# A decoder layer on eight cores: self attention's value products with the operands exchanged

## The chip, the cores and the metric

One Trainium2 chip, all 8 cores, one program. Each core works on 4 of the 32 sequences and nothing passes between cores. The metric is the device time in microseconds (us) of the slowest core, as the median of several runs. On each core five engines run their own lists of instructions and meet at semaphores: TensorE (PE, with its weight loads shown apart as PEld), VectorE (DVE), ScalarE (ACT), GpSimd (POOL) and SyncE (SP), which issues most DMAs.

## The reference, cut to what matters

The layer is self attention, cross attention over a context of 1500 rows, and a mixture of experts, each followed by a layer norm. The change lies in self attention, which is grouped: 16 query heads share 4 groups of keys and values, the head's width is 8, a sequence has 56 rows.

```
def _L0_attn_ref(x, Wq, Wk, Wv, Wp, bp):
    q = jnp.einsum('btc,hdc->bthd', x, Wq)
    k = jnp.einsum('btc,gdc->btgd', x, Wk)
    v = jnp.einsum('btc,gdc->btgd', x, Wv)
    k = jnp.repeat(k, GROUP_SIZE, axis=2)
    v = jnp.repeat(v, GROUP_SIZE, axis=2)
    scores = jnp.einsum('bqhd,bkhd->bhqk', q, k) * scale
    scores = jnp.where(causal, scores, -jnp.inf)
    p = jax.nn.softmax(scores, axis=-1)
    out = jnp.einsum('bhqk,bkhd->bqhd', p, v)
    return out.reshape(b, t, c) @ Wp.T + bp
x = _layernorm(x + _L0_attn_ref(...))
x = _layernorm(x + _L0_xattn_ref(x, ctx_768, ...))
x = _layernorm(x + _L0_ffn_ref(...))
```

## The kernel before, in words

A core takes its 4 sequences as 2 pairs of 112 rows (PT = 112, p = 0 and 1). `schedule()` writes one list of work items by hand; every engine walks this list and runs the items for which it has a function, so the list is the order on each engine. Everything before the item ("scores", 0, 0) is the prologue.

Self attention of a pair p runs through these items. S0q and S0k make queries, keys and values. S1 with j = 0 to 3 makes scores with queries in the partitions, only for their row maxima, which VectorE reduces into `m_pl` (L857). S2 transposes those maxima and VectorE adds them into the queries. S3 with group g = 0 to 3 makes the scores again with keys in the partitions, and ScalarE takes the exponent of each group into `p_s[keys, g, (j, query)]` (L726). S4 multiplies with the values: one float32 matmul for a group, with the 112x32 values `v_s` as weights (8 values, and a column of ones that gives the sum) and 448 columns of `p_s` moving. The four groups write to four strips of 32 partitions. So the sums lie with heads in the partitions: ScalarE copies them to `m_pl` (L708), item O has TensorE transpose them in four pieces (L514), and VectorE then takes the reciprocal (L869) and scales (L871) into the rows `o_s`. S5 transposes `o_s`, ScalarE copies, S6 multiplies with the output weights, VectorE adds the residual (L877), and stats1, x1 do the layer norm with GpSimd's help (L1044, L1046). S7 and S8 turn the normed rows into the cross attention's queries.

Pair 0 does this at once. Pair 1's S0 to S2 lie between pair 0's items, and its S3, S4 and O lie between the twelve "max" items of the first sequence. Such an item is one matmul on TensorE (L604) into one of two banks and one reduction on VectorE (L904); after the twelfth, VectorE reduces once more (`negm`, L907), TensorE turns that into a row (mrow, L549), and the scores of cross attention begin (L625 to L627). The "fill" items are matmuls on zeros that nobody reads (L692). Pair 1's S5 to S8 come later, between the cross attention's steps.

PSUM banks of the items of a pair go in turn through two banks of a lane (`take`, `give`, `bank_of`): an item waits until the items before it in its lane have been read. `Bank = k % 2` with k the place of the item in its lane.

Of the kernel before, what the change touches and what calls it, by code (L numbers as in the profile page):

```python
# [6 lines left out]
ALU = mybir.AluOpType  # L7
# [53 lines left out]
def schedule():  # L61
# [19 lines left out]
    add(("fill", 3, 0), ("ct", 0, 0), ("S2", 0), ("S0k", 1), ("S3", 0, 0), ("S3", 0, 1), ("S0q", 1), ("S3", 0, 2),  # L81
        ("S3", 0, 3))
    groups("S1", 1, 0, 1)
    groups("S4", 0, 0, 1, 2, 3)
    add(("S1", 1, 2), ("fill", 2, 0), ("O", 0), ("S1", 1, 3), ("S5", 0), ("S6", 0), ("stats1", 0), ("S2", 1),
        ("prod_qk", 1), ("x1", 0), ("fill", 3, 0), ("S7", 0), ("S8", 0, 0), ("xq_lo", 0, 0), ("S8", 0, 1),
        ("xq_lo", 0, 1), ("w", 0), ("ct", 0, 1))

    between = {0: [("S3", 1, 0), ("ct", 0, 2)], 1: [("S3", 1, 1)], 2: [("prod_vo", 0)], 3: [("S3", 1, 2), ("v", 0, 0)],
               4: [("w", 1), ("S3", 1, 3)], 5: [("prod_vo", 1)], 6: [("S4", 1, 0), ("S4", 1, 1), ("S4", 1, 2), ("S4", 1, 3)],  # L90
               7: [("v", 0, 1)], 8: [("O", 1), ("w", 2)], 9: [("ct", 1, 0)], 10: [("w", 3)], 11: [("v", 0, 2), ("fill", 2, 2)]}
    for k in range(MAXES):
# [70 lines left out]

OF_PAIR = ("S0q", "S0k", "S1", "S2", "S3", "O", "S5", "S6", "S7", "S8")
OF_FIRST = ("mrow", "Y", "X2T", "logits")
# [16 lines left out]
def bass_decoder_layer(nc, x_t, x_n, ctx_n, ctx_t, s_w, s_wp_t, s_bias, x_wqk, x_wvo, gate_w, w_all, consts, out):  # L182
    with ExitStack() as ctx:
# [15 lines left out]
        def sems(names):  # L199
# [239 lines left out]
        def _(pe):  # L439
# [56 lines left out]
            def S4(item, p, g):  # L496

                freed(pe, ("S3", p, g))
                if p == 1 and g == 0:
                    take(item)  # L500
                ins = mm(sums_bank(p)[32 * g:32 * g + 32, 0:SJ * PT], v_s[p][:, g, :], p_s[0:PT, g, :],
                         start=True, stop=True, skip_group_check=True)
                if g == SG - 1:
                    ins.then_inc(lane_full[1] if p else s4_full, 1)

            def O(item, p):

                bank = take(item)
                if p:
                    freed(pe, ("S4", 1, 0))  # L510
                else:
                    pe.wait_ge(ou_set, 1)
                for j in range(SJ):
                    ins = nc.tensor.transpose(bank[0:PT, j * 128:(j + 1) * 128], m_pl[p][:, j, 0:PT], ident[:, :])  # L514
                give(item, ins)

            def S5(item, p):
                bank = take(item)
                freed(pe, ("O", p))
                give(item, nc.tensor.transpose(bank[:, 0:PT], o_s[p][:, :], ident[0:PT, 0:PT]))  # L520
# [166 lines left out]
            def fill(item, count, stage):  # L687
# [3 lines left out]
                for _ in range(count):  # L691
                    mm(ps_b[0][:, 1, :] if stage else ps_a[0][:, :], warm[:, 0:128], warm[:, :], start=True, stop=True)  # L692

            stages = {"S0q": S0q, "S0k": S0k, "S1": S1, "S2": S2, "S3": S3, "S4": S4, "O": O, "S5": S5, "S6": S6, "S7": S7,
                      "S8": S8, "mrow": mrow, "Y": Y, "X2T": X2T, "logits": logits, "prod_qk": prod_qk,
                      "prod_vo": prod_vo, "max": maxima, "scores": scores, "sums": sums, "gu": gu, "turn": turn_hid,
# [7 lines left out]
        def _(act):  # L704
# [16 lines left out]
            def S3(item, p, g):  # L721
                full(act, item)
                if p == 1 and g == 0:
# [3 lines left out]
                    .then_inc(free(item), 1)  # L727

            def S4(item, p, g):

                if g == SG - 1:
                    if p:
                        full(act, ("S4", 1, 0))
                    else:
                        act.wait_ge(s4_full, 1)
# [77 lines left out]
            def split_hid(item, j):  # L813
# [18 lines left out]
        def _(dve):  # L832
# [332 lines left out]
```

## Time and profile before

| what | value |
|---|---|
| median of 3 runs | 163.85 us (163.25 to 164.33) |
| the profiled execution's own time | 162.68 us |
| its span on the slowest core (core 3) | 160.9 us |
| spans of the 8 cores | 158.5 to 160.9 us |
| mean granted TensorE clock, by core | 0.967 to 0.996 |
| PE, PEld, DVE, ACT, POOL busy on core 3 | 88%, 65%, 70%, 56%, 38% |
| chain that ended last, by engine | PE 59%, DVE 26%, DMA 4%, issue 4%, POOL 3%, ACT 2% |

The span runs from the first to the last instruction on a core; 1.8 us of the run's time lie outside it. Busy time of TensorE is the union of modelled matmuls, which overlap in the pipeline: the distance between two starts says more than a duration. All rows below are of core 3 unless they name another.

### The profile page before, as it was taken

What the parts mean: (1) busy time and instruction counts of PE and PEld (TensorE: products, weight loads), DVE (VectorE), ACT (ScalarE), POOL (GpSimd) and SP (SyncE); (2) the same over time, 40 slices, a digit from 0 to 9 for tenths busy, and PEclk for the clock granted to TensorE, in tenths of its full rate; (3) what the DMA queues carried; (4) which work ended last, traced back from release to release, by engine and by line L of the source; (5) the groups of instructions that cost most, each with busy time, mean ns of one, the idle gap of its engine ahead of it and who ended that gap; (6) DMA issues with size and microseconds to landing.
All of it is one profiled execution on the core that took longest, in us unless ns stands there. A gap on an engine that the chain in (4) does not pass through costs nothing.

```text
span 160.9 us, 2253 instructions; the slowest of 8 cores (158.5 to 160.9 us)
## 1 busy us (share of the span) xinstructions
PE 141.2 (88%) x759; PEld 105.3 (65%) x759; DVE 111.9 (70%) x231; ACT 89.3 (56%) x157; POOL 61.6 (38%) x68
## 2 busy tenths in 40 slices
PE   6698888897897799998899999999799997999960
PEld 2174636663564587886678878798587775867840
DVE  6457564768189948389997898749747597788552
ACT  3031521885597067879587776676758723444420
POOL 7014003499989421754573802623460001401001
PEclk9999999999999789999999999999999999999998
DMA  6899620055565601310430001300000000000000
GB/s 117 187 222 231 162 78 0 0 144 145 147 112 182 194 5 48 94 52 4 110 128 2 0 0 17 130 0 0 0 4 0 0 0 2 0 2 4 14 0 14
DMA packets 4819, 10.26 MB, mean 64 GB/s; under 512 B 676, under 2 KB 2900, under 8 KB 4808
## 3 DMA queue, kind: packets, MB, share of 16 engines
q1 hardware_dynamic: 4520, 9.68, 23.0%
q10 hardware_dynamic: 288, 0.45, 1.5%
q8 instruction: 6, 0.10, 0.3%
q14 instruction: 5, 0.04, 0.1%
HBM read 10.01 MB, written 0.11 MB: 63 GB/s over the span
## 4 chain that ended last, share of the span: by engine, by line
PE 59%; DVE 26%; DMA 4%; issue 4%; POOL 3%; ACT 2%; POOLq 0%; SPq 0%; DVEq 0%
DVE mx L904 6%; DVE p_lo L912 6%; PE ps_a L604 6%; PE ps_u L640 5%; PE ps_u L642 4%; PE ps_u L641 4%; PE ps_b L625 4%; PE ps_b L626 4%; PE ps_b L627 4%; DMA sw<-in_s_w 4%; DVE r_ln L927 3%; PE ps_b L683 2%; PE ps_a L658 2%; PE ps_a L660 2%; PE ps_a L659 2%
## 5 line engine op out<-in xcount | busy, mean ns | idle before, releaser
L904 DVE TENSOR_REDUCE mx<-ps_a 112x1 f32<-112x500 f32 x48 | 31.1, 672 | 12.9 <-PE ps_a L604 12.7
L912 DVE TENSOR_TENSOR p_lo<-p_whole,p_hi 125x896 fp32r<-125x896 f32 x24 | 32.2, 1346 | 5.5 <-ACT p_whole L798 5.5
L796 ACT ACTIVATE p_hi<-ps_b 125x896 fp32r<-125x896 f32 x24 | 22.1, 920 | 23.3 <-PE ps_b L627 23.1
L604 PE MATMUL ps_a<-ct_hi,xq_hi 96*112 96x500 f32 x48 | 18.7, 416 | 4.1 <-DVE mx L904 3.2
L798 ACT ACTIVATE p_whole<-ps_b 125x896 f32<-125x896 f32 x24 | 21.9, 913 | 0.0
L1070 POOL TENSOR_TENSOR v_lo<-v_raw,v_hi 125x384 fp32r<-125x384 f32 x12 | 13.2, 1100 | 18.3 <-ACT v_hi L708 18.2
L1044 POOL TENSOR_TENSOR rstd<-mv,eps 112x1 f32<-112x1 f32 x6 | 3.2, 538 | 43.7 <-DVE mv L882 43.7
L640 PE MATMUL ps_u<-p_hi,v_hi 125*97 125x448 f32 x48 | 18.4, 383 | 0.2 <-DVE p_lo L912 0.2
L1064 POOL TENSOR_TENSOR ct_lo<-ct_raw,ct_hi 96x500 fp32r<-96x500 f32 x12 | 15.9, 1326 | 6.0 <-ACT ct_hi L708 6.0
L625 PE MATMUL ps_b<-xq_hi,ct_hi 97*125 97x448 f32 x48 | 18.1, 377 | 0.0
L626 PE MATMUL ps_b<-xq_lo,ct_hi 96*125 96x448 f32 x48 | 17.9, 372 | 0.0
L642 PE MATMUL ps_u<-p_hi,v_lo 125*96 125x448 f32 x48 | 17.8, 370 | 0.0
L627 PE MATMUL ps_b<-xq_hi,ct_lo 96*125 96x448 f32 x48 | 17.7, 370 | 0.0
L641 PE MATMUL ps_u<-p_lo,v_hi 125*97 125x448 f32 x48 | 17.7, 370 | 0.0
L604 PEld LDWEIGHTS ps_a<-ct_hi,xq_hi 96*112 96x112 f32 x48 | 8.2, 175 | 9.5 <-issue 7.4
L811 ACT ACTIVATE p_s<-ps_a 112x256 f32<-112x256 f32 x18 | 6.9, 385 | 12.9 <-PE ps_a L660 12.8
L1076 POOL TENSOR_TENSOR gu_lo<-w_raw,gu_hi 128x768 fp32r<-128x768 f32 x6 | 11.2, 1862 | 7.0 <-ACT gu_hi L708 7.0
L683 PE MATMUL ps_b<-wd_hl,v_hi 128*112 128x256 f32 x36 | 10.4, 341 | 0.4 <-DVE v_lo L998 0.4
L625 PEld LDWEIGHTS ps_b<-xq_hi,ct_hi 97*125 97x125 f32 x48 | 9.0, 188 | 2.5 <-ACT xq_hi L708 0.5
L993 DVE SCALAR_TENSOR_TENSOR ct_raw<-ps_a,wt,p_s 112x256 f32<-112x256 f32 x16 | 7.7, 482 | 4.2 <-ACT p_s L811 3.9
L626 PEld LDWEIGHTS ps_b<-xq_lo,ct_hi 96*125 96x125 f32 x48 | 9.2, 191 | 1.0
L627 PEld LDWEIGHTS ps_b<-xq_hi,ct_lo 96*125 96x125 f32 x48 | 9.1, 191 | 0.9
(215 smaller groups left out, 284.5 us busy)
## 6 DMA issues: line engine op xcount, KB each, us to landing
w_raw<-in_w_all SPq DMA_DIRECT2D x9, 384.0 KB, 3.9
ct_raw<-in_ctx_t SPq DMA_DIRECT2D x12, 187.5 KB, 4.6
v_raw<-in_ctx_n SPq DMA_DIRECT2D x4, 562.5 KB
p_whole<-in_x_wqk SPq DMA_DIRECT2D x1, 448.0 KB, 7.7
p_whole<-in_x_wvo SPq DMA_DIRECT2D x1, 448.0 KB, 8.3
sw<-in_s_w ACTq DMA_DIRECT2D x1, 256.0 KB, 6.1
cst<-in_consts ACTq DMA_DIRECT2D x1, 181.5 KB, 3.5
xt<-in_x_t SPq DMA_DIRECT2D x1, 112.0 KB, 3.7
```

The lines of the kernel that those rows point to most:

```text
L604: mm(ps_a[k % 2][0:PT, 0:CHUNK], xq_hi[0:CX, n, r * PT:(r + 1) * PT], ct_hi[0:CX, s, chunk * CHUNK:(chunk + 1) * CHUNK], start=True, stop= ...
L625: mm(dst, ct_hi[:, s, keys], xq_hi[:, n, :], start=True, stop=False)
L626: mm(dst, ct_hi[0:CX, s, keys], xq_lo[:, n, :], start=False, stop=False)
L627: ins = mm(dst, ct_lo[:, s, keys], xq_hi[0:CX, n, :], start=False, stop=True)
L640: mm(ps_u[0:CX + 1, 0:XR], v_hi[0:KT, s, t, :], hi, start=(t == 0), stop=False, skip_group_check=True)
L641: mm(ps_u[0:CX + 1, 0:XR], v_hi[0:KT, s, t, :], lo, start=False, stop=False, skip_group_check=True)
L642: ins = mm(ps_u[0:CX, 0:XR], v_lo[0:KT, s, t, :], hi, start=False, stop=(t == NT - 1), skip_group_check=True)
L796: act_f(p_hi[use % 3][0:KT, :, :], src, ACT.Exp, scale=X_SCALE)
L798: act_f(p_raw[use % 2][0:KT, :, :], src, ACT.Exp, scale=X_SCALE).then_inc(exp_raw, 1)
L904: reduce(mx[:, r, chunk:chunk + 1], ps_a[k % 2][0:PT, 0:CHUNK], AX.X, ALU.max).then_inc(a_max, 1)
L912: tt(p_lo[use % 3][0:KT, :, :], p_raw[use % 2][0:KT, :, :], bits(p_hi[use % 3][0:KT, :, :]), ALU.subtract).then_inc(plo_set, 1)
L1064: ptt(ct_lo[:, s, cols], ct_raw[0:CX, c, :], bits(ct_hi[0:CX, s, cols]), ALU.subtract)\
```

## The change

S4 exchanges its operands: for every group and every j, the 112x112 probabilities are the weights and 9 columns of values (8 and the ones) move. That makes 16 float32 matmuls for a pair instead of 4, and their results lie with the tokens in the partitions. ScalarE's copy and the item O on TensorE go; O stays on VectorE and reads the sums where S4 left them. O no longer takes a place in the lanes. In the list, S4's four groups are spread: for pair 0 between S1 of pair 1, before which they now begin, with two fill matmuls gone and S5 ahead of the last S1; for pair 1 after the max items 6, 7, 8 and 9 (counted from 0), instead of all after 6, and O after item 9 instead of 8. In the diff the list comes first, then TensorE's S4 and O, ScalarE's S4, and VectorE's O.

```diff
-        ("S3", 0, 3))
-    groups("S1", 1, 0, 1)
-    groups("S4", 0, 0, 1, 2, 3)
-    add(("S1", 1, 2), ("fill", 2, 0), ("O", 0), ("S1", 1, 3), ("S5", 0), ("S6", 0), ("stats1", 0), ("S2", 1),
+        ("S3", 0, 3), ("S4", 0, 0), ("S1", 1, 0), ("S4", 0, 1), ("S4", 0, 2), ("S1", 1, 1), ("S4", 0, 3), ("O", 0),
+        ("S1", 1, 2), ("S5", 0), ("S1", 1, 3), ("S6", 0), ("stats1", 0), ("S2", 1),
...
-               4: [("w", 1), ("S3", 1, 3)], 5: [("prod_vo", 1)], 6: [("S4", 1, 0), ("S4", 1, 1), ("S4", 1, 2), ("S4", 1, 3)],
-               7: [("v", 0, 1)], 8: [("O", 1), ("w", 2)], 9: [("ct", 1, 0)], 10: [("w", 3)], 11: [("v", 0, 2), ("fill", 2, 2)]}
+               4: [("w", 1), ("S3", 1, 3)], 5: [("prod_vo", 1)], 6: [("S4", 1, 0)], 7: [("v", 0, 1), ("S4", 1, 1)],
+               8: [("S4", 1, 2), ("w", 2)], 9: [("S4", 1, 3), ("O", 1), ("ct", 1, 0)], 10: [("w", 3)], 11: [("v", 0, 2), ("fill", 2, 2)]}
...
-OF_PAIR = ("S0q", "S0k", "S1", "S2", "S3", "O", "S5", "S6", "S7", "S8")
+OF_PAIR = ("S0q", "S0k", "S1", "S2", "S3", "S5", "S6", "S7", "S8")
...
-                ins = mm(sums_bank(p)[32 * g:32 * g + 32, 0:SJ * PT], v_s[p][:, g, :], p_s[0:PT, g, :],
-                         start=True, stop=True, skip_group_check=True)
+                for j in range(SJ):
+                    cols = slice(128 * j + 32 * g, 128 * j + 32 * g + SD + 1)
+                    ins = mm(sums_bank(p)[0:PT, cols], p_s[0:PT, g, j * PT:(j + 1) * PT], v_s[p][:, g, 0:SD + 1],
+                             start=True, stop=True, skip_group_check=True)
...
-            def O(item, p):
-                bank = take(item)
...
-                for j in range(SJ):
-                    ins = nc.tensor.transpose(bank[0:PT, j * 128:(j + 1) * 128], m_pl[p][:, j, 0:PT], ident[:, :])
-                give(item, ins)
...
-            def S4(item, p, g):
...
-                    ins = copy(m_pl[p][:, :, 0:PT], sums_bank(p)[:, 0:SJ * PT].rearrange("p (j n) -> p j n", j=SJ))
-                    ins.then_inc(free(("S4", 1, 0)) if p else ou_set, 1)
...
             def O(item, p):
-                o = bank_of(item)[0:PT, :].rearrange("p (j g d) -> p j g d", j=SJ, g=SG)
-                full(dve, item)
+                o = sums_bank(p)[0:PT, :].rearrange("p (j g d) -> p j g d", j=SJ, g=SG)
+                if p:
+                    full(dve, ("S4", 1, 0))
+                else:
+                    dve.wait_ge(s4_full, 1)
```

TensorE's list around pair 0's S4, before. The first two pairs of rows are S1 of pair 1 (a mask matmul and a score matmul), L501 is S4, L692 the fill, L514 the transposes of O, L520 is S5.

```order
L476 MATMUL ps_b<-mask_b,ident_b 112x448
L478 MATMUL ps_b<-k_s,q_s 112x448
L476 MATMUL ps_b<-mask_b,ident_b 112x448
L478 MATMUL ps_b<-k_s,q_s 112x448
L501 MATMUL ps_a<-p_s,v_s 32x448 x4
L476 MATMUL ps_b<-mask_b,ident_b 112x448
L478 MATMUL ps_b<-k_s,q_s 112x448
L692 MATMUL ps_a<-warm 128x512 x2
L514 MATMUL ps_u<-cst,m_pl 112x128 x4
L476 MATMUL ps_b<-mask_b,ident_b 112x448
L478 MATMUL ps_b<-k_s,q_s 112x448
L520 MATMUL side<-cst,o_s 128x112
```

The same place in the changed kernel, where S1 is L474 and L476, S4 is L501 and S5 is L512:

```order
L501 MATMUL ps_a<-v_s,p_s 112x9 x4
L474 MATMUL ps_b<-mask_b,ident_b 112x448
L476 MATMUL ps_b<-k_s,q_s 112x448
L501 MATMUL ps_a<-v_s,p_s 112x9 x8
L474 MATMUL ps_b<-mask_b,ident_b 112x448
L476 MATMUL ps_b<-k_s,q_s 112x448
L501 MATMUL ps_a<-v_s,p_s 112x9 x4
L474 MATMUL ps_b<-mask_b,ident_b 112x448
L476 MATMUL ps_b<-k_s,q_s 112x448
L512 MATMUL ps_u<-cst,o_s 128x112
L474 MATMUL ps_b<-mask_b,ident_b 112x448
L476 MATMUL ps_b<-k_s,q_s 112x448
```

S4 now starts ahead of the first S1 of pair 1 and ends behind the second; the last S1 has moved behind S5.

VectorE's list at the same place, before: L857 reduces an S1, L869 and L871 are O, L877 adds the residual behind S6.

```order
L857 TENSOR_REDUCE m_pl<-ps_b 112x4 x3
L869 RECIPROCAL rl_s<-ps_u 112x16
L871 TENSOR_TENSOR o_s<-ps_u,rl_s 112x4x4x8
L857 TENSOR_REDUCE m_pl<-ps_b 112x4
L877 TENSOR_TENSOR ps_u<-ps_u,x_rows 112x128
```

In the changed kernel:

```order
L839 TENSOR_REDUCE m_pl<-ps_b 112x4 x2
L854 RECIPROCAL rl_s<-ps_a 112x16
L856 TENSOR_TENSOR o_s<-ps_a,rl_s 112x4x4x8
L839 TENSOR_REDUCE m_pl<-ps_b 112x4 x2
L863 TENSOR_TENSOR side<-side,x_rows 112x128
```

Two reductions instead of one now stand between O and the residual.

TensorE's list around pair 1's S4, before, from the max item 6 to item 11 (L604 is a max, L501 S4, L514 the transposes of O):

```order
L604 MATMUL ps_a<-ct_hi,xq_hi 112x500
L501 MATMUL ps_b<-p_s,v_s 32x448 x4
L604 MATMUL ps_a<-ct_hi,xq_hi 112x500 x2
L514 MATMUL ps_b<-cst,m_pl 112x128 x4
L604 MATMUL ps_a<-ct_hi,xq_hi 112x500 x3
```

In the changed kernel (L596 is a max):

```order
L596 MATMUL ps_a<-ct_hi,xq_hi 112x500
L501 MATMUL ps_b<-v_s,p_s 112x9 x4
L596 MATMUL ps_a<-ct_hi,xq_hi 112x500
L501 MATMUL ps_b<-v_s,p_s 112x9 x4
L596 MATMUL ps_a<-ct_hi,xq_hi 112x500
L501 MATMUL ps_b<-v_s,p_s 112x9 x4
L596 MATMUL ps_a<-ct_hi,xq_hi 112x500
L501 MATMUL ps_b<-v_s,p_s 112x9 x4
L596 MATMUL ps_a<-ct_hi,xq_hi 112x500 x2
```

Four matmuls of S4 now stand between one max and the next, four times over, and no transposes.

## Rows read from the trace of the kernel before

**Rows 1.** TensorE's timeline around pair 0's S4: start, us, engine, line, names, [idle before]

```profile
17.97 0.52 PE L493 MATMUL side<-q_hm,k_s 128*112 128x448 f32 x1
19.06 0.40 PE L476 MATMUL ps_b<-mask_b,ident_b 112*112 112x448 bf16 x1 [0.56 <-DVE q_s L842]
...
19.98 0.96 PE L501 MATMUL ps_a<-p_s,v_s 112*32 112x448 f32 x8
...
21.76 0.60 PE L514 MATMUL ps_u<-cst,m_pl 128*112 128x128 f32 x4
...
23.77 0.47 PE L526 MATMUL ps_u<-swp,o_t 128*112 128x128 f32 x2 [0.35 <-ACT o_t L708]
```

**Rows 2.** ScalarE's timeline in the same stretch

```profile
18.61 0.55 ACT L726 ACTIVATE p_s<-side 112x448 f32<-112x448 f32 x1
21.01 0.55 ACT L708 ACTIVATE m_pl<-ps_a 128x448 f32<-128x448 f32 x1 [1.84 <-PE ps_a L501]
```

**Rows 3.** VectorE's timeline in the same stretch

```profile
22.40 0.26 DVE L869 RECIPROCAL rl_s<-ps_u 112x16 f32<-112x16 f32 x1 [0.26 <-PE ps_u L514]
22.69 0.29 DVE L871 TENSOR_TENSOR o_s<-ps_u,rl_s 112x128 f32<-112x128 f32 x1
22.90 0.62 DVE L857 TENSOR_REDUCE m_pl<-ps_b 112x4 f32<-112x448 f32 x1
24.27 0.30 DVE L877 TENSOR_TENSOR ps_u<-ps_u,x_rows 112x128 f32<-112x128 f32 x1 [0.76 <-PE ps_u L526]
```

**Rows 4.** Timeline of weight loads (PEld), three places

```profile
7.94 0.28 PEld L469 LDWEIGHTS side<-sw,xt 128*112 128x112 f32 x2
...
23.76 0.27 PEld L526 LDWEIGHTS ps_u<-swp,o_t 128*112 128x112 f32 x2 [0.53 <-ACT o_t L708]
...
24.55 0.96 PEld L585 LDWEIGHTS ps_b<-p_whole 64*128 64x128 f32 x8
...
136.50 0.17 PEld L575 LDWEIGHTS side<-gw_hi,x2t_hi 128*112 128x112 f32 x1
...
136.69 0.18 PEld L577 LDWEIGHTS side<-gw_hi,x2t_lo 128*112 128x112 f32 x1
```

**Rows 5.** TensorE's timeline: pair 1's S4, the first scores, and two maxima later

```profile
35.67 0.96 PE L501 MATMUL ps_b<-p_s,v_s 112*32 112x448 f32 x8
...
42.75 0.47 PE L625 MATMUL ps_b<-xq_hi,ct_hi 97*125 97x448 f32 x1
...
59.39 0.62 PE L604 MATMUL ps_a<-ct_hi,xq_hi 96*112 96x500 f32 x2
59.85 0.37 PE L640 MATMUL ps_u<-p_hi,v_hi 125*97 125x448 f32 x1
```

**Rows 6.** VectorE's timeline through the maxima around pair 1's S4

```profile
37.08 1.26 DVE L904 TENSOR_REDUCE mx<-ps_a 112x1 f32<-112x500 f32 x2 [0.63 <-PE ps_a L604]
...
38.75 1.98 DVE L904 TENSOR_REDUCE mx<-ps_a 112x1 f32<-112x500 f32 x3
40.77 0.17 DVE L907 TENSOR_REDUCE negm<-mx 112x4 f32<-112x12 f32 x1
```

**Rows 7.** First scores and second negm in two cores' timelines: core 0, then core 7

```profile
41.95 0.47 PE L625 MATMUL ps_b<-xq_hi,ct_hi 97*125 97x448 f32 x1
58.74 0.17 DVE L907 TENSOR_REDUCE negm<-mx 112x4 f32<-112x12 f32 x1
...
43.51 0.47 PE L625 MATMUL ps_b<-xq_hi,ct_hi 97*125 97x448 f32 x1
60.29 0.17 DVE L907 TENSOR_REDUCE negm<-mx 112x4 f32<-112x12 f32 x1
```

**Rows 8.** Core 6: first negm, first scores, and a stretch (busy us by engine, PEclk, DMA)

```profile
38.88 0.17 DVE L907 TENSOR_REDUCE negm<-mx 112x4 f32<-112x12 f32 x1
...
41.68 0.94 PE L625 MATMUL ps_b<-xq_hi,ct_hi 97*125 97x448 f32 x1
...
39.00:42.50 3.50, 3.31 (x13) 1.92 (x14) 0.05 (x1) 1.79 (x3) 3.19 (x3) 0.52 0.54 167
```

More of the change, by code:

```diff
@@ L299, in bass_decoder_layer @@
         lane_free = [sem(f"lane_free{p}") for p in range(2)]
-        warm_set, filled, rows_set, masks_set, prod_full, qk_set, vo_set, w_hi_set, w_pool, s4_full, ou_set = sems(
-            "warm_set filled rows_set masks_set prod_full qk_set vo_set w_hi_set w_pool s4_full ou_set")
+        warm_set, filled, rows_set, masks_set, prod_full, qk_set, vo_set, w_hi_set, w_pool, s4_full, o_set = sems(
+            "warm_set filled rows_set masks_set prod_full qk_set vo_set w_hi_set w_pool s4_full o_set")
         q_hi_set, k_hi_set, rl_set, xr_set = sems("q_hi_set k_hi_set rl_set xr_set")
@@ L500, in S4, with S5 @@
                     take(item)
-                ins = mm(sums_bank(p)[32 * g:32 * g + 32, 0:SJ * PT], v_s[p][:, g, :], p_s[0:PT, g, :],
-                         start=True, stop=True, skip_group_check=True)
+                for j in range(SJ):
+                    cols = slice(128 * j + 32 * g, 128 * j + 32 * g + SD + 1)
+                    ins = mm(sums_bank(p)[0:PT, cols], p_s[0:PT, g, j * PT:(j + 1) * PT], v_s[p][:, g, 0:SD + 1],
+                             start=True, stop=True, skip_group_check=True)
                 if g == SG - 1:
                     ins.then_inc(lane_full[1] if p else s4_full, 1)
-            def O(item, p):
+            def S5(item, p):
                 bank = take(item)
@@ L511, in O @@
                 else:
-                    pe.wait_ge(ou_set, 1)
-                for j in range(SJ):
-                    ins = nc.tensor.transpose(bank[0:PT, j * 128:(j + 1) * 128], m_pl[p][:, j, 0:PT], ident[:, :])
-                give(item, ins)
-            def S5(item, p):
-                bank = take(item)
-                freed(pe, ("O", p))
+                    pe.wait_ge(o_set, 1)
                 give(item, nc.tensor.transpose(bank[:, 0:PT], o_s[p][:, :], ident[0:PT, 0:PT]))
@@ L692, in fill @@
                     mm(ps_b[0][:, 1, :] if stage else ps_a[0][:, :], warm[:, 0:128], warm[:, :], start=True, stop=True)
-            stages = {"S0q": S0q, "S0k": S0k, "S1": S1, "S2": S2, "S3": S3, "S4": S4, "O": O, "S5": S5, "S6": S6, "S7": S7,
-                      "S8": S8, "mrow": mrow, "Y": Y, "X2T": X2T, "logits": logits, "prod_qk": prod_qk,
+            stages = {"S0q": S0q, "S0k": S0k, "S1": S1, "S2": S2, "S3": S3, "S4": S4, "S5": S5, "S6": S6, "S7": S7, "S8": S8,
+                      "mrow": mrow, "Y": Y, "X2T": X2T, "logits": logits, "prod_qk": prod_qk,
                       "prod_vo": prod_vo, "max": maxima, "scores": scores, "sums": sums, "gu": gu, "turn": turn_hid,
@@ L727, in S3 @@
                     .then_inc(free(item), 1)
-            def S4(item, p, g):
[L731 to L735, printed above, removed]
-                    ins = copy(m_pl[p][:, :, 0:PT], sums_bank(p)[:, 0:SJ * PT].rearrange("p (j n) -> p j n", j=SJ))
-                    ins.then_inc(free(("S4", 1, 0)) if p else ou_set, 1)
             def S5(item, p):
@@ L816, in split_hid @@
                 copy(ring(h_hi, j, H_RING, HW), turn_banks[j % 2]).then_inc(h_hi_set, 1)
-            stages = {"S0q": S0q, "S0k": S0k, "S3": S3, "S4": S4, "S5": S5, "S7": S7, "S8": S8, "mrow": mrow, "X2T": X2T,
+            stages = {"S0q": S0q, "S0k": S0k, "S3": S3, "S5": S5, "S7": S7, "S8": S8, "mrow": mrow, "X2T": X2T,
                       "prod_qk": prod_qk, "prod_vo": prod_vo, "ct": split_ct, "v": split_v,
@@ L871, in O @@
                 tt(o_s[p][:, :].rearrange("p (g j d) -> p j g d", g=SG, j=SJ), o[:, :, :, 0:SD],
-                   over(rl[:, :, :, None], [PT, SJ, SG, SD]), ALU.mult).then_inc(free(item), 1)
+                   over(rl[:, :, :, None], [PT, SJ, SG, SD]), ALU.mult)\
+                    .then_inc(free(("S4", 1, 0)) if p else o_set, 1)
             def S6(item, p):
```

## The prediction

> **What bounds the kernel now.** I began with the chain of waits, to see on which engine the end rests near the change. Up to the first scores it runs step by step through every link of pair 0's self attention and then through the maxima, so this stretch has next to no slack, and the timelines of the engines show which link ends last.
>
> For pair 0 the reader is to see this. ScalarE's last exponent ends at 19.16 [rows 2], but TensorE has put two S1 of pair 1 first, for whose queries it sits idle 0.56 us before 19.06. S4 starts at 19.98 and the transposes of O at 21.76, 1.78 later [rows 1]; between them ScalarE's copy takes 21.01 to 21.56 [rows 2]. VectorE takes up O at 22.40, is on the next instruction at 22.90, and adds the residual at 24.27 as soon as S6 (23.77) is done [rows 1, 3]. That add leads to the norm, the cross queries and the first max.
>
> For pair 1 S4 takes 35.67 to some 36.5, and VectorE waits 0.63 us for the max behind it; from 37.08 to `negm` at 40.77 VectorE is then nearly always reducing [rows 5, 6]. The scores start at 42.75, 1.98 after `negm` [rows 5, 6].
>
> Whether a shift at the scores reaches the end, two cores tell: core 7 starts its scores 1.56 us after core 0 and reaches the second `negm` 1.55 us after it; from scores to that `negm` both need 16.8 us [rows 7]. A late start is passed on whole.
>
> **The change, part by part.**
>
> *The price of one pass.* A float32 matmul is two passes in the trace, each with its own weight load (S4's 4 matmuls are x8 [rows 1]). Before, S4's cost was the 448 moving columns; now only 9 move, and the load of 112 columns of probabilities decides. No row shows a float32 matmul with 112x112 weights and 9 columns moving, so I bound its pass. The nearest: three loads of 112 columns with 8 columns moving start 0.19 us apart from first to third, 0.095 a pass (the middle one is left out); float32 loads of 112 columns with 32 moving: (0.28 - 0.18) = 0.10 for the second. Below: the two loads of S6, 0.27 - 0.18 = 0.09. Above: 128 columns, (0.96 - 0.18) / 7 = 0.11 [rows 4]. I take 0.097, between the two nearest. A group of S4 (4 matmuls, 8 passes) is then 0.78 us, a pair's S4 3.1 us. It replaces 0.9 us of S4 and four transposes, so TensorE has more to do, not less. What speaks for the change is latency: copy and transposes leave the way from S4 to O, and S4 can begin sooner.
>
> *Pair 0.* TensorE is free at about 18.4 (the last S3 starts at 17.97 and ends, pipeline included, at 18.49 [rows 1]), and the first probabilities are long there. S4 group 0: 18.4 to 19.18, which also fills the idle 0.56. An S1 takes 0.46 (two from 19.06 to 19.98 [rows 1]): to 19.64. Groups 1 and 2: to 21.20. S1: to 21.66. Group 3: to 22.44. With some 0.2 for the last pass to come through, VectorE takes O at 22.6 instead of 22.40: removing a copy and four transposes gains nothing here, since the S1 products and the longer S4 fill the same time. From O to S6 it is 1.37 us (22.40 to 23.77 [rows 1, 3]), so S6 would start at 23.97. But the last S1 now stands behind S5, so its reduction comes late and stands in VectorE's list just ahead of the residual add: S5 at about 23.3, S1 from 23.5, its result at 24.1, the reduction 0.62 [rows 3] to 24.7. The add goes from 24.27 to about 24.7: **+0.4 us**. The transposes of the maxima (S2), next behind S6, wait for the same reduction; they end in time for the norm.
>
> *Pair 1.* All starts 0.4 later: group 0 at 36.07. Each of the four groups is followed by one max of 0.23 (two from 59.39 to 59.85 [rows 5]). VectorE needs 0.67 for a reduction (three from 38.75 to 40.77 [rows 6]), TensorE 0.78 + 0.23 = 1.01 for a group and a max: VectorE, busy before, now waits for TensorE four times. Group 3 ends at 36.07 + 4 x 0.78 + 3 x 0.23 = 39.88; O at 40.08, 0.5 until the next instruction [rows 3], two reductions of 0.67: `negm` at 41.92 instead of 40.77, **+1.15 us**, of which 0.4 came from pair 0 and 0.75 is new.
>
> *At no cost.* ScalarE loses 0.55 us twice; it waited 1.84 us for the first of the two [rows 2], so its time was no bound. The two fills that go are in the list above already, as free time. DMA issues and SP's list don't change, nor do GpSimd's; its splits of context and weights merely start with pair 0's shift. O's leaving the lanes only swaps the two banks of S5 to S8.
>
> *The sum.* Scores start about 1.1 us later, and by [rows 7] the end too. Against the profiled execution's own time, 162.68 + 1.1 = 163.8. The median of the runs is 1.17 above that execution, so the median goes to 163.85 + 1.1, about **164.9 us**. With 0.09 for a pass each pair gains 0.22 (32 passes), with 0.11 it loses 0.42: 164.5 and 165.8 are the bounds of this case.
>
> *A rule of the Trainium skill against a row.* The second and third of the three loads start under 0.1 us after their forerunner, while each takes 0.17 to 0.18 us [rows 4]: loads of all 128 rows run into each other and into the matmuls between. The Trainium skill's page "TensorE: Matmul & The Clock Gate", in its section on what overlaps among packed matmuls, says that a weight load overlaps a matmul in flight only if the two use different row groups. By that rule S4's passes, all on the same 112 rows, would stand one behind the other at the load's full length; by the row they don't, and I keep 0.097. It is the last of the rivals.
>
> **The rivals.** I call 1% (1.6 us) what a measurement of this kernel can tell from no change: faster is below 162.2, slower above 165.5.
>
> *The clock falls as well.* Core 6 shows it: from 39.0 to 42.5 its granted clock averages 0.52, that is 1.2 GHz for nearly all of it, and from `negm` to scores it needs 2.80 us instead of 1.98: 0.8 us more [rows 5, 6, 8]. Before the fall, TensorE had waited for VectorE between its maxima. For it: in both S4 stretches TensorE now mostly loads weights and multiplies little, and the second is where core 6 lost its clock. Against it: core 3 went from `negm` to scores in 1.98 us, and TensorE will have no gaps between the loads. Price 0.8 in one stretch, up to 1.7 (half of 3.5 us) with both or with more on the path: 165.7 to 166.6, say 166. The Trainium skill's page "TensorE: Matmul & The Clock Gate", in its part on the clock gate, says that the clock is granted by how busy the engine has lately been; whether weight loads count as that, no row here decides.
>
> *Faster: passes cost less than any row.* If a pass took 0.05 us, group 3 of pair 0 would end at 21.2, O would start a good 1.0 earlier and the add 0.8 earlier; in pair 1 TensorE's 0.63 for a group and a max would fall below VectorE's 0.67, VectorE would be the bound and gain another 1.0: 162.0. It breaks even at about 0.08, where the groups of pair 1 cost four times 0.87 and pair 0 gains a little. For it: the 32-column loads of the old S4 are short. Against it: no load of 112 columns in [rows 4] follows another faster than 0.09.
>
> *The shift is swallowed.* The stretch from 43 to 54 us has waits of its own, VectorE's on data of GpSimd and TensorE's on VectorE. If those, which start with pair 0 alone, set the pace, the 0.75 goes and part of the 0.4: 163.9 to 164.2. Against it: [rows 7].
>
> *Loads do not overlap.* With 0.18 a pass the eight groups cost 0.66 more each, 5.3 in all: about 170. Against it: the three loads of [rows 4].
>
> **How the numbers follow.** The forecast's own case 0.46, of which 0.10 lies above 165.5 by its upper bound; the clock 0.25, nearly all slower; swallowed 0.16; faster 0.10, of which 0.06 gains more than 1%, and the rest lies between 162.2 and break-even; no overlap 0.03. So slower 0.10 + 0.24 + 0.03 = 0.37, faster 0.06, within 1% the remaining 0.57. The predicted time is that of the first case, 164.9. The range goes from 163.2, which takes in the swallowed shift and a pass a little under break-even, to 166.8, above the clock's price: outside are most of the faster case, the case without overlap, and a clock that falls more than twice.
>
> **What would show each step.** Loads of S4 about 0.097 apart, 32 in a pair; O of pair 0 at +0.2 and the residual add at +0.4 against [rows 3], with a reduction just ahead of it; pair 1's maxima each waiting for TensorE, about 1.0 apart, and `negm` at +1.15 against [rows 6], each relative to the start of that core's first products; scores 1.98 behind `negm`; PEclk at 1.00 in both stretches. The prediction is wrong if loads follow each other below 0.08, if `negm` comes no later, or if it comes later and the end does not.

## The result, and the profile after

The changed kernel takes **176.75 us** (median of 5 runs, 175.47 to 179.05); the kernel before took 163.25 us (5 runs, 162.47 to 164.33) on the same chip. The ratio is 1.0787 with a 95% interval of 1.0702 to 1.0872: slower by 8%, some 13.5 us, and far outside the predicted 163.2 to 166.8. (The ratios leave out runs in which one die's cores took longer, at a lower clock, than the other's; two of the changed kernel's five runs remain, with core means of the clock from 0.88 to 0.955 and without the profiled one of 175.9 us, and where a kernel below has no ratio, too few remain.)

The page of the changed kernel, of its slowest core 6 (busy us and share, the granted clock in 40 slices, the chain by engine, and the two groups of the maxima: busy and mean, then idle time before them). The last two lines are from the page of the kernel before, of its slowest core 3 (the clock, and VectorE's maxima):

```profile
span 173.8 us, 2323 instructions; the slowest of 8 cores (163.0 to 173.8 us)
...
PE 156.5 (90%) x795; PEld 121.1 (70%) x797; DVE 112.7 (65%) x231; ACT 88.6 (51%) x155; POOL 61.5 (35%) x68
...
PEclk9999965555555997899999999999999999999998
...
PE 64%; DVE 23%; DMA 4%; issue 3%; POOL 2%; ACT 1%; SPq 0%; POOLq 0%; DVEq 0%
...
L890 DVE TENSOR_REDUCE mx<-ps_a 112x1 f32<-112x500 f32 x48 | 31.4, 673 | 22.3 <-PE ps_a L596 22.1
...
L596 PE MATMUL ps_a<-ct_hi,xq_hi 96*112 96x500 f32 x48 | 21.9, 480 | 3.4 <-DVE mx L890 2.6
...
PEclk9999999999999789999999999999999999999998
...
L904 DVE TENSOR_REDUCE mx<-ps_a 112x1 f32<-112x500 f32 x48 | 31.1, 672 | 12.9 <-PE ps_a L604 12.7
```

Before, the shares of the chain were PE 59% and DVE 26%; now TensorE has 64%, and VectorE waits 22.1 us for TensorE ahead of the maxima instead of 12.7. The row to look at is PEclk: fives from the seventh slice to the thirteenth, where the kernel before has nines. The same core by stretches (busy us of PE, PEld, DVE, ACT, POOL, then the granted clock):

```profile
18.00:22.00 4.00, 3.66 (x33) 3.24 (x32) 2.15 (x5) 0.00 (x0) 0.00 (x0) 1.00 0.35 131
23.00:34.00 11.00, 9.46 (x38) 7.34 (x38) 3.84 (x9) 3.55 (x8) 2.36 (x4) 0.50 0.00 0
34.00:46.00 12.00, 12.00 (x46) 9.34 (x45) 4.75 (x7) 6.64 (x13) 8.73 (x9) 0.50 0.34 98
46.00:57.00 11.00, 10.40 (x40) 7.34 (x41) 3.34 (x7) 1.87 (x5) 3.78 (x3) 0.51 0.51 143
```

From 18 to 22 us TensorE runs S4 of pair 0 at full clock (2.4 GHz), with weight loads in progress for 3.24 of the 4 us. From 22.6 to 56.8 the granted clock is 0.50, that is 1.2 GHz. Before, this core had two short falls in this part, from 39.1 to 42.5 behind pair 1's S4 [rows 8] and from 49.4 to 52.8. Now six of the eight cores fall in or right behind pair 0's S4 (the falls start between 20.1 and 24.0 us), and the other two in pair 1's.

What the change costs without a fall is seen on cores 4 and 7, which keep the clock through pair 0. Core 4's timelines (start, us, engine, line, names), TensorE's first, then VectorE's:

```profile
17.38 0.53 PE L491 MATMUL side<-q_hm,k_s 128*112 128x448 f32 x1
17.74 0.86 PE L501 MATMUL ps_a<-v_s,p_s 112*112 112x9 f32 x8
18.47 0.40 PE L474 MATMUL ps_b<-mask_b,ident_b 112*112 112x448 bf16 x1
...
18.91 1.65 PE L501 MATMUL ps_a<-v_s,p_s 112*112 112x9 f32 x16
20.41 0.38 PE L474 MATMUL ps_b<-mask_b,ident_b 112*112 112x448 bf16 x1
...
20.83 0.86 PE L501 MATMUL ps_a<-v_s,p_s 112*112 112x9 f32 x8
...
21.73 0.26 DVE L854 RECIPROCAL rl_s<-ps_a 112x16 f32<-112x16 f32 x1
...
23.18 0.63 DVE L839 TENSOR_REDUCE m_pl<-ps_b 112x4 f32<-112x448 f32 x1 [0.33 <-PE ps_b L476]
23.72 0.29 DVE L863 TENSOR_TENSOR side<-side,x_rows 112x128 f32<-112x128 f32 x1
```

Sixteen passes take 20.41 - 18.91 = 1.50 us, 0.094 each; eight take 18.47 - 17.74 = 0.73, 0.091 each. From the last S3 to O it is 21.73 - 17.38 = 4.35 us, against 22.40 - 17.97 = 4.43 before [rows 1, 3]; to the residual add 6.34 against 6.30.

At half clock the same things look like this on core 6, pair 1's S4 between the maxima, VectorE's reductions there, and the first scores:

```profile
42.56 1.53 PE L501 MATMUL ps_b<-v_s,p_s 112*112 112x9 f32 x8
43.94 0.74 PE L596 MATMUL ps_a<-ct_hi,xq_hi 96*112 96x500 f32 x1
44.47 1.53 PE L501 MATMUL ps_b<-v_s,p_s 112*112 112x9 f32 x8
...
44.72 0.68 DVE L890 TENSOR_REDUCE mx<-ps_a 112x1 f32<-112x500 f32 x1 [1.24 <-PE ps_a L596]
46.63 0.68 DVE L890 TENSOR_REDUCE mx<-ps_a 112x1 f32<-112x500 f32 x1 [1.24 <-PE ps_a L596]
...
51.76 0.17 DVE L893 TENSOR_REDUCE negm<-mx 112x4 f32<-112x12 f32 x1
...
54.55 0.94 PE L617 MATMUL ps_b<-xq_hi,ct_hi 97*125 97x448 f32 x1
```

A pass now takes (43.94 - 42.56) / 8 = 0.17 us, and the maxima are 46.63 - 44.72 = 1.91 us apart.

Stage by stage, from the starts in the timelines (us; S3 is the first score matmul of pair 0's S3, the first max its matmul):

| stage | before | after, no fall in it | after, fallen |
|---|---|---|---|
| S3 to residual add | 8.36 | 8.40 (core 4) | 8.45 (core 6) to 9.87 (core 2) |
| S3 to first max | 13.82 | 13.88 | 17.4 to 18.9 (six cores) |
| first max to `negm` | 11.04 | | 11.7 to 13.5; 19.7 on cores 5 and 6 |
| `negm` to scores | 1.98; 2.80 on cores with a fall | | 2.80 |
| scores to second `negm` | 16.8; 17.3 and 18.4 on three cores | 16.9 | up to 19.6 |
| second `negm` to the end | 99.8 | 99.8 | 99.8 |

Core 6 is 173.8 - 158.7 = 15.1 us longer than it was: 0.6 ahead of S3, 3.6 to the first max, 8.65 to `negm`, nothing from there to the scores (2.80 in both), and 2.2 to the second `negm`. From there to the end both need 99.8. Nearly all of it lies where the clock is 0.50.

### The profile page after: what moved, and what is told of

Read it like the earlier page. It is cut to its first block, busy times and chain, and to the rows that moved or that the text cites. A ratio compares the mean times of both kernels' runs of the same rounds, so it can differ in the third digit from the quotient of the medians.

```text
span 173.8 us, 2323 instructions; the slowest of 8 cores (163.0 to 173.8 us)
## 1 busy us (share of the span) xinstructions
PE 156.5 (90%) x795; PEld 121.1 (70%) x797; DVE 112.7 (65%) x231; ACT 88.6 (51%) x155; POOL 61.5 (35%) x68
## 3 DMA queue, kind: packets, MB, share of 16 engines
q1 hardware_dynamic: 4520, 9.68, 20.9%
## 4 chain that ended last, share of the span: by engine, by line
PE 64%; DVE 23%; DMA 4%; issue 3%; POOL 2%; ACT 1%; SPq 0%; POOLq 0%; DVEq 0%
PE ps_a L596 7%; DVE p_lo L898 6%; DVE mx L890 5%; PE ps_u L632 5%; DMA p_whole<-in_x_wqk 4%; PE ps_u L634 4%; PE ps_u L633 4%; PE ps_b L617 4%; PE ps_b L618 4%; PE ps_b L619 4%; PE ps_b L501 3%; DVE r_ln L913 3%; PE ps_b L587 2%; PE side L532 2%; PE ps_b L675 2%
## 5 line engine op out<-in xcount | busy, mean ns | idle before, releaser
L890 DVE TENSOR_REDUCE mx<-ps_a 112x1 f32<-112x500 f32 x48 | 31.4, 673 | 22.3 <-PE ps_a L596 22.1
L778 ACT ACTIVATE p_hi<-ps_b 125x896 fp32r<-125x896 f32 x24 | 22.1, 920 | 23.3 <-PE ps_b L619 23.1
L596 PE MATMUL ps_a<-ct_hi,xq_hi 96*112 96x500 f32 x48 | 21.9, 480 | 3.4 <-DVE mx L890 2.6
L617 PE MATMUL ps_b<-xq_hi,ct_hi 97*125 97x448 f32 x48 | 18.8, 391 | 0.0
L596 PEld LDWEIGHTS ps_a<-ct_hi,xq_hi 96*112 96x112 f32 x48 | 9.6, 204 | 7.6 <-issue 6.0
```

Of the source, the lines that this page charges most:

```text
L596: mm(ps_a[k % 2][0:PT, 0:CHUNK], xq_hi[0:CX, n, r * PT:(r + 1) * PT], ct_hi[0:CX, s, chunk * CHUNK:(chunk + 1) * CHUNK], start=True, stop= ...
L617: mm(dst, ct_hi[:, s, keys], xq_hi[:, n, :], start=True, stop=False)
L778: act_f(p_hi[use % 3][0:KT, :, :], src, ACT.Exp, scale=X_SCALE)
L890: reduce(mx[:, r, chunk:chunk + 1], ps_a[k % 2][0:PT, 0:CHUNK], AX.X, ALU.max).then_inc(a_max, 1)
```

## Experiments

The theory after the result: with probabilities as weights TensorE loads weights nearly without pause and moves few columns, and the clock falls on that. The rivals: the new order of the list, the two fills that went, or latency that the plain sum missed. In what follows *stretch 0* is 18 to 30 us and *stretch 1* is 34 to 46 us, and a core "falls" in one where its mean granted clock there is below 0.95. In a profile of the kernel before, no core falls in stretch 0 and two (1 and 6, both 0.86) in stretch 1.

**Which half: e2 changes pair 0 alone, e3 pair 1 alone.** Both kernels keep the old code beside the new, switched by pair; the other pair's part of the list is the old one.

```diff
+NEW = (True, False)        # e2; (False, True) in e3
...
+                if NEW[p]:
+                    for j in range(SJ):
...
+                else:
+                    ins = mm(sums_bank(p)[32 * g:32 * g + 32, 0:SJ * PT], v_s[p][:, g, :], p_s[0:PT, g, :],
```

> Only pair 0 has the changed S4 and the changed order of its list; pair 1 is as in the kernel before. Theory A: the clock falls at 20 to 24 us on most cores as in the changed kernel, but is back before the first scores since pair 1's S4 does not prolong it: 167 to 171 us. Theory B (plain work on the path, clock a side effect): +0.1 to +0.4, 163.5 us.

> Only pair 1 has the changed S4, spread between the maxima 6 to 9; pair 0 is as in the kernel before. Theory A: TensorE's clock is full up to about 36 us and falls at 37 to 41 us on most cores, with twice the price per S4 group while it is down: 165 to 169 us. Theory B: +0.6 to +0.8, 164 us.

Measured, beside 162.63 for the kernel before: e2 171.77 (4 runs, ratio 1.0513, interval 1.041 to 1.0616), e3 166.75 (4 runs, 1.0226, 1.014 to 1.0312). In e2 all eight cores fall in stretch 0 (0.61 to 0.71), and the first max is at 17.4 to 18.6 instead of 13.82. In e3 none falls in stretch 0 and all eight in stretch 1 (0.57 to 0.74). The falls of e2 are not all short although pair 1's S4 is the old one: six cores come back between 30.8 and 33.0 us, cores 1 and 4 only at 46.9 and 48.8, and these two are the slowest (167.7 and 171.4 us). Core 6 of e3 falls only at 38.6, behind the groups of S4, and VectorE is busy without a pause from there to `negm`, so it shows pair 1's plain price. Its S4 starts, its reductions, and its two stretches:

```profile
34.25 0.92 PE L507 MATMUL ps_b<-v_s,p_s 112*112 112x9 f32 x8
...
36.54 0.68 DVE L927 TENSOR_REDUCE mx<-ps_a 112x1 f32<-112x500 f32 x1 [0.34 <-PE ps_a L620]
37.56 0.68 DVE L927 TENSOR_REDUCE mx<-ps_a 112x1 f32<-112x500 f32 x1 [0.34 <-PE ps_a L620]
...
40.05 0.17 DVE L930 TENSOR_REDUCE negm<-mx 112x4 f32<-112x12 f32 x1
...
18.00:30.00 12.00, 9.95 (x63) 6.15 (x62) 6.89 (x15) 4.37 (x11) 2.12 (x4) 1.00 0.10 37
34.00:46.00 12.00, 11.21 (x60) 8.08 (x62) 4.63 (x10) 5.05 (x11) 9.14 (x8) 0.72 0.54 148
```

The maxima are 1.02 us apart, with VectorE waiting 0.34 for TensorE each time, and from S4 to `negm` it is 40.05 - 34.25 = 5.80 against 40.77 - 35.67 = 5.10 [rows 5, 6]: 0.70 more. Each half brings a fall of its own, and pair 0's costs more.

**The columns alone: e1.** The same kernel as the change, the same loads in the same order, but each matmul moves all 32 columns of the values instead of 9. The columns beyond the ninth go to places that nobody reads.

```diff
-                    cols = slice(128 * j + 32 * g, 128 * j + 32 * g + SD + 1)
-                    ins = mm(sums_bank(p)[0:PT, cols], p_s[0:PT, g, j * PT:(j + 1) * PT], v_s[p][:, g, 0:SD + 1],
+                    cols = slice(128 * j + 32 * g, 128 * j + 32 * g + 32)
+                    ins = mm(sums_bank(p)[0:PT, cols], p_s[0:PT, g, j * PT:(j + 1) * PT], v_s[p][:, g, :],
```

> The changed kernel, but each of S4's 16 matmuls of a pair moves all 32 columns of its values (8 values, then ones) instead of 9; weights, loads, order and results that are read stay the same. Theory A (the clock falls because TensorE multiplies too little between S4's loads): 3.5 times as many moved columns at the same pace of loads, so the clock falls less often or for less long: 165 to 172 us, loads still 0.09 to 0.10 apart. Theory B (the loads themselves, or the new order and its waits, bring the clock down or cost the time): no difference, 175 to 179 us.

Measured: 168.26 (4 runs, 164.7 to 168.56) beside 162.63. What it settles is in the trace. Core 3 of e1, TensorE and its two stretches:

```profile
18.30 0.88 PE L501 MATMUL ps_a<-v_s,p_s 112*112 112x32 f32 x8
19.46 1.67 PE L501 MATMUL ps_a<-v_s,p_s 112*112 112x32 f32 x16
21.38 0.88 PE L501 MATMUL ps_a<-v_s,p_s 112*112 112x32 f32 x8
...
18.00:30.00 12.00, 10.28 (x79) 8.31 (x78) 6.18 (x14) 3.50 (x9) 1.21 (x3) 1.00 0.09 35
34.00:46.00 12.00, 11.65 (x64) 8.19 (x64) 5.68 (x11) 5.49 (x10) 10.17 (x8) 0.72 0.51 145
```

The groups start as far apart as with 9 columns (1.16 and 1.92 us here, 1.17 and 1.92 on core 4 of the change), so nothing is slower or faster by itself. Yet in stretch 0 all eight cores keep 1.00, where six of the change's fell and, on the same chip as e1, all eight of e2's with the same list up to there. All eight reach the first max 13.90 behind S3. PEld is busy for 8.31 of the 12 us here and for 8.25 on core 4 of the change: the loads are the same, only the columns differ. (TensorE as a whole is no busier either, 10.28 against 10.30 us.) In stretch 1, 32 columns were not enough: all eight fall (0.57 to 0.72).

**The order: e6 has the new operands in the old list with its fills, e7 the old operands in the new list, without the two fills** (in e7 both O stand one place later, behind the third S1 and behind max 10). e5 is the change with its two fills put back, behind the third S1.

```diff
-        ("S1", 1, 2), ("S5", 0), ("S1", 1, 3), ("S6", 0), ("stats1", 0), ("S2", 1),
+        ("S1", 1, 2), ("fill", 2, 0), ("S5", 0), ("S1", 1, 3), ("S6", 0), ("stats1", 0), ("S2", 1),
```

> The operands exchanged as in the changed kernel, but the list's order of before (pair 0's S4 behind two S1 of pair 1, all groups in a row, with the two fills; pair 1's S4 all behind the max 6). Theory A: the clock falls in both stretches on most cores, 170 to 180 us. Theory D (the new order of the list brings the clock down): it holds as in the kernel before, and only the plain work shows, some 2 us: 165 us.

> The kernel before with the new order alone: operands of S4, copy and transposes as before, S4 spread as in the changed kernel, the two fills gone, O of pair 1 behind the max 10. Theory A: the clock falls no more often than before (448 columns move in each group); each group now stands alone and costs some 0.4 us: 163 to 166 us. Theory D: falls at 20 to 24 and at 37 to 41 us on most cores, over 168 us.

> The changed kernel with the two fill matmuls put back behind the third S1 of pair 1, where they stood before. Theory A (the clock falls because S4 moves few columns): it falls all the same at 20 to 24 us on most cores, 172 to 179 us. Theory C (the clock falls because these two fills are gone): it holds in pair 0's stretch on most cores, the second stretch still falls, 165 to 170 us.

Measured, beside 163.09: e6 176.58 (2 runs, 170.27 and 182.9), e7 170.07 and e5 170.84 (one run each). Stretch 0 of core 0 of e6, then of e7 with its first group of S4, then of e5:

```profile
18.00:30.00 12.00, 10.96 (x64) 8.65 (x64) 4.56 (x11) 1.02 (x3) 1.21 (x3) 0.72 0.11 43
...
18.00:30.00 12.00, 9.97 (x54) 5.25 (x53) 5.49 (x13) 2.84 (x8) 1.21 (x3) 1.00 0.13 47
...
17.86 0.94 PE L499 MATMUL ps_a<-p_s,v_s 112*32 112x448 f32 x2
...
18.00:30.00 12.00, 10.57 (x77) 8.26 (x77) 6.47 (x15) 3.52 (x9) 1.57 (x4) 1.00 0.15 52
```

With the new operands in the old order all eight cores fall in stretch 0 (0.63 to 0.78). With the old operands in the new order six keep 1.00; two fall later, from 26.4 and 28.2 us. So the new operands bring the fall in either order, and the new order without them does not bring it at 20 to 24 us. e7's 170.07, above the 163 to 166 expected, has two parts. A single group of the old S4 takes 0.94 us, as long as all four side by side [rows 1] (0.96 for x8), so to spread them costs time; where the clock holds, the first max is at 15.10 and `negm` 13.30 after it, and the spans are 161.6 to 163.8 us. The two cores that fall are the slowest, 166.7 and 168.3, with the first max at 17.8; whether the order or the missing fills bring these later falls, e7 does not tell apart.

e5 was the surprise. I had put the fills down as idle time that nobody misses; with the two back, six of eight cores keep the clock in stretch 0, where without them 6, 8 and 7 of eight fall (the change, e2, e10). Those six reach the first max at 13.88 and have spans of 161.9 to 164.5 us; the 170.84 is core 4's, one of the two that fall. So the fills cost nothing there, and their removal was part of the cause. (Stretch 1 has no fill put back, and all eight fall in it, 0.57 to 0.93.) The theory has to be put wider: not the loads by themselves, but how little TensorE multiplies in the whole stretch, whoever does the multiplying. Where the multiplying stands matters too: e6 has the same two fills, but S4's 32 passes in a row ahead of them, and all eight cores fall.

**More fills: e4 puts two behind each of the eight groups of S4; e10 puts eight behind S8 of pair 0 instead**, to see whether a fall can be cut short.

```diff
-        ("S3", 0, 3), ("S4", 0, 0), ("S1", 1, 0), ("S4", 0, 1), ("S4", 0, 2), ("S1", 1, 1), ("S4", 0, 3), ("O", 0),
+        ("S3", 0, 3), ("S4", 0, 0), ("fill", 2, 0), ("S1", 1, 0), ("S4", 0, 1), ("fill", 2, 0), ("S4", 0, 2), ("fill", 2, 0), ("S1", 1, 1),
+        ("S4", 0, 3), ("fill", 2, 0), ("O", 0),
...
-        ("xq_lo", 0, 1), ("w", 0), ("ct", 0, 1))
+        ("fill", 8, 0), ("xq_lo", 0, 1), ("w", 0), ("ct", 0, 1))
```

> The changed kernel with two matmuls on zeros (512 columns each, 0.43 us for both) put behind each of the eight S4 groups: 3.4 us more work for TensorE, most of it on the path. Theory A: the clock stays at 1.00 in both stretches and the time falls in spite of the work: 165.5 to 168 us. Theory B: slower than the changed kernel by what of the fills is on the path: 177 to 180 us.

> The changed kernel with eight more matmuls on zeros (512 columns each, 1.7 us at 2.4 GHz, 3.4 us at 1.2 GHz) between the cross queries of pair 0 and the first max, behind the stretch in which the clock falls. Theory A: a dense stretch gives the clock back, so a fall that starts at 20 to 24 us ends by 33 us on all cores and none lasts 20 us or more; the second fall at 37 to 42 us stays; slowest core 167 to 172 us. Theory E (once it has fallen, it stays down until some other event): falls of 20 to 34 us as in the changed kernel, 176 us or more.

Measured: e4 169.42 (4 runs, 165.17 to 172.28) beside 162.63; e10 171.74 (one run) beside 163.25. Stretch 1 of core 3 and of core 5 of e4:

```profile
34.00:46.00 12.00, 11.03 (x77) 8.14 (x76) 5.23 (x11) 5.84 (x12) 9.65 (x9) 1.00 0.55 162
...
34.00:46.00 12.00, 11.94 (x59) 8.31 (x57) 5.75 (x11) 5.25 (x10) 10.38 (x8) 0.67 0.54 152
```

In e4 no core falls in stretch 0, and in stretch 1 six of eight hold, where e1 and e3 lost all. But the fills now stand on the path: the first max comes at 15.02, 1.14 later than on the change's cores without a fall, and `negm` 13.0 after it, 1.3 more than on core 6 of e3. The six cores that hold have spans of 160.7 to 163.3 us, the two that fall 165.3 and 166.6; the median of the runs, 169.42, lies above the 165.5 to 168 expected. In e10 seven of eight fall in stretch 0; the last of these falls ends at 35.6 us, where core 6 of the change stayed down to 56.8, and all eight fall in stretch 1. It is one execution, with falls whose length differs from core to core anyway, so whether the late fills cut the first fall short stays open; they do not prevent the second.

**Is there a version that wins?** e8 is e2 with e1's 32 columns. e9 is e8 with S4 ahead of three of the four S1, two of them behind the residual. **e11 keeps the old operands, fills included, and only moves pair 0's S4 and O ahead**, with the later S1 where VectorE has room. The lists of e9 (against the change) and e11 (against the kernel before):

```diff
-        ("S3", 0, 3), ("S4", 0, 0), ("S1", 1, 0), ("S4", 0, 1), ("S4", 0, 2), ("S1", 1, 1), ("S4", 0, 3), ("O", 0),
+        ("S3", 0, 3), ("S4", 0, 0), ("S4", 0, 1), ("S1", 1, 0), ("S4", 0, 2), ("S4", 0, 3), ("O", 0),
+        ("S1", 1, 1), ("S5", 0), ("S6", 0), ("stats1", 0),
...
```

```diff
-    groups("S1", 1, 0, 1)
     groups("S4", 0, 0, 1, 2, 3)
-    add(("S1", 1, 2), ("fill", 2, 0), ("O", 0), ("S1", 1, 3), ("S5", 0), ("S6", 0), ("stats1", 0), ("S2", 1),
-        ("prod_qk", 1), ("x1", 0), ("fill", 3, 0), ("S7", 0), ("S8", 0, 0), ("xq_lo", 0, 0), ("S8", 0, 1),
+    add(("S1", 1, 0), ("O", 0), ("fill", 2, 0), ("S1", 1, 1), ("S5", 0), ("S6", 0), ("stats1", 0),
+        ("S1", 1, 2), ("x1", 0), ("S1", 1, 3), ("prod_qk", 1), ("fill", 3, 0), ("S7", 0), ("S8", 0, 0), ("S2", 1),
...
```

> Only pair 0 has the changed S4, its matmuls move 32 columns instead of 9, its list's order is the new one; pair 1 is as before. Theory A: the clock holds through pair 0's stretch as with 32 columns in both pairs, and what is left is the plain price of pair 0: +0.1 us on the first max, no measurable difference, 162.5 to 164 us against 171.8 with 9 columns. Theory B (loads bring the clock down): 168 to 172 us.

> Pair 0 with the exchanged operands and 32 moving columns, in another order: all of S4 ahead of S1 of pair 1 but for one S1 after the second group, O next, and the later S1 products behind the residual add and the norm, so that no reduction stands ahead of O or of the add; pair 1 as before. Theory A, if the clock holds: the add and the first max come 0.5 to 0.9 us earlier than before, 162 to 163 us against 163.1. If the clock falls in pair 0's stretch, 165 us or more. Theory B (loads alone cost the clock): 168 us or more.

> The kernel before, operands, copy and transposes as they were, with S4 and O of pair 0 ahead of pair 1's S1 products, the later two S1 behind the norm's statistics, and the two fills kept. Theory A: four matmuls of 448 columns need 0.9 us where the exchanged ones need 3.0, so this order gains more with the old operands than with the new: the first max 1.2 to 1.7 us earlier, clock as before, 161.5 to 162 us. If the order itself brings the clock down: 164 us or more.

Measured: e8 164.58 (10 runs, beside 163.09; ratio 1.0075, 1.0025 to 1.0125). No core falls in stretch 0, the first max is at 13.89 and `negm` 11.03 after it. So 23 more columns in each matmul reduce e2's 5.1% to 0.75%, which shows in the times of whole runs too that in this order the moved columns decide. The 0.75% that is left, 1.2 us and more than expected, does not show in the stages up to `negm`. In the profile four cores fall in stretch 1 (0.86 or 0.87) where two of the kernel before do, which may account for it, but one execution of each does not show that.

e9 takes 168.1 (4 runs, beside 163.25): with the groups of S4 closer together and fewer S1 among them, six of eight cores fall again (0.64 to 0.72), 32 columns or not; on the two that hold, the add is 0.42 earlier but the first max only 0.02, at 13.80. So 32 columns are no safeguard by themselves.

e11 **162.76** (12 runs, beside 163.25; ratio 0.9938, 0.9893 to 0.9983). No core falls in stretch 0. Core 2 of e11, the first S3, the residual add and the first max:

```profile
14.65 0.53 PE L492 MATMUL ps_u<-q_hm,k_s 128*112 128x448 f32 x1
...
22.15 0.30 DVE L876 TENSOR_TENSOR ps_u<-ps_u,x_rows 112x128 f32<-112x128 f32 x1 [0.43 <-PE ps_u L525]
...
28.02 0.48 PE L603 MATMUL ps_a<-ct_hi,xq_hi 96*112 96x500 f32 x1 [0.63 <-ACT xq_hi L707]
```

The add is 7.50 after S3 instead of 8.36, the first max 13.37 instead of 13.82, and so it is on all eight cores. The first max was expected 1.2 to 1.7 us earlier, and 161.5 to 162 us: the add gained 0.86, and half of that is lost again on the way to the first max, where the later S1 now stand. By the runs e11 is 0.6% faster than before; the interval just excludes no change, and the gain is below the 1% that the prediction took as the least to be told apart. It comes from an order of its own, not the change's, with the copy and the transposes still in place.

## Why the prediction was wrong, step by step

- **The price of a pass** was right: 0.091 to 0.094 us by the starts, 0.097 predicted, within the bounds. The Trainium skill's page "TensorE: Matmul & The Clock Gate", in its section on LDWEIGHTS, makes a load's time go by its columns, by its formula an estimated 93 ns for 112. The trace agrees with that in the distance between passes at full clock, and shows 0.17 at half.
- **Loads overlap**: a load of S4 lasts 0.18 us on core 4, as in [rows 4], and the passes are 0.094 apart on the same 112 rows. The row was the right guide here. The Trainium skill's page "TensorE: Matmul & The Clock Gate", in its section on what overlaps among packed matmuls, lets a weight load overlap a matmul in flight only where the row groups differ; for these loads the measurement differs and decides.
- **Pair 0's plain latency** was mis-sized. O was to come 0.2 late and came 0.08 early; the residual add was to be 0.4 late and was 0.04 late. Of that 0.36, 0.28 comes from O, the rest from the last S1, which followed S5 more closely than I let it. The reduction just ahead of the add is there (23.18 on core 4), and the add follows it, as predicted.
- **Pair 1's plain latency** was right: maxima 1.02 apart (1.01), 0.70 more to `negm` (0.75), shown on the one core that kept the clock so far. Scores 1.98 behind `negm` failed: 2.80, with the clock down.
- **A shift is passed on whole** was right from the second `negm` on, 99.8 us to the end in both kernels. Ahead of it a fallen core added up to 2.8 us more.
- **The clock** is the step that failed. It stood among the rivals with a chance of 0.25 and a price of 0.8 to 1.7 us. The mechanism was named, the chance too low and the price too small by a factor of some eight: 13.5 us were measured, and nearly all of the slowest core's 15.1 lie in fallen stretches. Two pieces of reasoning were at fault. The first: "TensorE will have no gaps between the loads" was set against a fall. On core 6 there were next to none ahead of it (PE 3.66 and PEld 3.24 of 4.00 us busy), and the clock fell all the same; e1 shows that with the same loads and more moved columns it does not. The second: I priced a fall by the one short fall in [rows 8], 3.5 us behind pair 1. Nothing said that a fall at pair 0, in a chain of small steps with many waits, would end as soon. In the change it lasts 10 us or more there, 34 on cores 5 and 6, and all the work on TensorE in it takes nearly twice as long, on the path.
- **The two fills that go "are in the list above already, as free time"** is a second failure of the same kind: in e5 six cores keep their clock with those two alone. Work that costs no time can still hold the clock.

The plain sum would have come to 0.06 us to the first max (13.88 against 13.82) and 0.70 to `negm`, 0.8 in all where 1.1 was forecast and well within the range. That the clock and not this sum decides is shown by e8, where pair 0's clock holds and all but 0.75% of e2's 5.1% is gone. (In the rival with passes of 0.05 us, group 3 of pair 0 would end at 18.4 + 32 x 0.05 + 2 x 0.46 = 20.9 and not 21.2, so O would start 1.3 us earlier and not 1.0; the forecast does not use it.)

The Trainium skill's page "TensorE: Matmul & The Clock Gate", in its part on the clock gate, says that the low clock is the default and that activity releases it. e4 and e5 agree so far, in that more work for TensorE kept the clock up on more cores. In e1 the clock held in stretch 0 with TensorE no busier by the row, and on core 6 of the change it fell behind 3.66 busy us of 4.00, mostly weight loads: the busy time in a row alone does not foretell the clock here.

What stays open: why some cores come back after 10 us and two only after 34, in one and the same program (pair 1's new S4 is not needed for a long fall: with the old one, in e2, two cores stay down for 24 and 27 us); which orders hold the clock, since e6 loses it with the fills and e9 with 32 columns; and whether pair 1's stretch can be held with the new operands at a cost below its 0.70, since 32 columns did not do it and the fills of e4 cost 1.3.

## What to carry to other kernels

Before operands are exchanged so that a large matrix becomes the weights and few columns move, ask of the stretch not only how long the loads take but what TensorE still multiplies in it, and look for a stretch nearby that has lost its clock already. Price a fall with everything on TensorE's path at half speed, on the slowest of all the cores. The length of a fall seen elsewhere is no bound, and work without pauses need not end it: on core 6 TensorE was busy for all of 34 to 46 us, and the clock stayed at 0.50. And where a change does two things, a shorter chain and another order, try each alone: here the change's order alone was slower (e7), and another order with the old operands brought the only gain, a small one (e11).

## What the runs showed of the hardware beyond that

- The clock fell although TensorE was hardly ever idle: on core 6 of the change it was busy for 3.66 of 4.00 us, 3.24 of them with loads in progress, right ahead of a fall to 0.50 that lasted from 22.6 to 56.8 us.
- The four strips of the old S4 ran side by side: two passes alone take 0.94 us (e7), all eight 0.96 [rows 1].
- The same program falls differently on each core: in one execution of the change two cores keep the clock through pair 0, four lose it for 10 to 14 us, and two for 34.
- At the lower clock a float32 pass with 112 columns of weights takes 0.17 us instead of 0.094, and one load 0.31 instead of 0.18 (core 6 of the change), so weight loads slow down with the clock as the matmuls do.
- Moving 32 columns under a load of 112 instead of 9 costs no time (groups 1.16 and 1.92 us apart in e1, 1.17 and 1.92 in the change): here the load sets the pace.
